# Reciprocal standard deviations moved from GpSimd to ScalarE, with four reorderings around them

### What is the reference?

```python
def _layernorm(x, axis=-1, eps=1e-05):
    ...
    return (x - m) / jnp.sqrt(v + eps)

x = L0_attn_x                                        # (4, 1024, 128)
# block 1 (192 inner channels)
x_inner, z = split(x @ W_in.T)
x_conv = silu(conv1d(x_inner, width 3, depthwise) + conv_b)
dt = softplus(x_conv @ dt_w.T + dt_b)
A_exp = exp(A * dt)
y = cumsum(x_conv * dt * A_exp, axis=1) * A_exp + x_conv * Dp
x = _layernorm(x + (y * silu(z)) @ W_out.T)
# block 2: 8 experts, the best two of a row weighted by their softmax scores, and a shared one
h = silu(x @ W1 + B1) * (x @ W3 + B3)
x = _layernorm(x + sum(c_e * (h_e @ W2_e + B2_e)) + shared(x))
```

### Which lines change?

ScalarE takes Ln of the variance plus eps, and Exp of -0.5 times that, for both normalisations. One set of tables that has both functions is loaded where the set for Exp was, and once more after ScalarE's last split. VectorE's additions of eps go, and its last stage takes the chunks two by two. The halo columns are projected into psDC in place of psDO, and the products of `steps_from_c` are ordered ahead of the wait for the last outer tap of AO. The four zero products behind the first projection go. GpSimd does its splits of w2 and of the later groups of w13 behind `decay_z`.

```diff
...
         y = sb("y", [P, 2, T])
-        minus_half = sb("minus_half", [P, NCH])
-        ve, ve2 = sb("ve", [P, NCH]), sb("ve2", [P, NCH])
+        eps = sb("eps", [P, 1])
+        log_var, log_var2 = sb("log_var", [P, NCH]), sb("log_var2", [P, NCH])
         r = sb("r", [P, NCH, P])
         stats, mv, rstd = sb("stats", [P, NCH, 6]), sb("mv", [P, NCH, 2]), sb("rstd", [P, NCH])
         x1T = sb("x1T", [P, T])
...
         psDF, psDO, psDC = psD[:, 0], psD[:, 1], psD[:, 2]
         own_sums = psD[:, 1:3]
         ps_dt = (psDF, psDC, psDO)
-        ps_halo = psDO[:, 0:4]
+        ps_halo = psDC[:, 0:4]
         ps_out, ps_turn = (psA[:, 0:HALF], psZA[:, 0:HALF]), (psC[:, 0:HALF], psZC[:, 0:HALF])
         ps_scores, ps_weights = psA[:, 0:NCH * NE], psDF
...
         x1_sums_done, x1_mean_ready, x1_rstd_ready = (sem(n) for n in (
             "x1_sums_done", "x1_mean_ready", "x1_rstd_ready"))
-        x1_var_ready, fin_var_ready = sem("x1_var_ready"), sem("fin_var_ready")
+        x1_log_ready, fin_log_ready = sem("x1_log_ready"), sem("fin_log_ready")
         x1_ready, x1_turned, x1_high, x1_copied, x1_low = (sem(n) for n in (
             "x1_ready", "x1_turned", "x1_high", "x1_copied", "x1_low"))
         scores_ready, scores_copied, shifted_ready, exps_ready, routing_steps = (sem(n) for n in (
...
                 pe.wait_ge(lead_loaded[0], 16)
                 project(psA[:, 0:T], win_a, x_front).then_inc(projected, 1)
-                keep_warm(psC, 4)
                 pe.wait_ge(lead_loaded[1], 16)
                 for n in range(2):
                     at = slice(n * HALF, (n + 1) * HALF)
...
                 pe.wait_ge(silu_done, 1)
                 step_from(psDF, DT_AA, AF, start=True)
                 pe.wait_ge(silu_done, 2)
+                steps_from_c()
                 pe.wait_ge(convolved, 10)
-                steps_from_c()
                 step_from(psDC, DT_CC, C, start=True)
                 pe.wait_ge(silu_done, 3)
                 steps_to_c()
...
                 if i == 1:
                     act.activation(x1h[:, at], ps_turn[i], ACT.Copy).then_inc(x1_high, 1)
+            def x1_inv_std(i):
+                at = slice(2 * i, 2 * i + 2)
+                act.wait_ge(x1_mean_ready, i + 1)
+                act.activation(log_var[:, at], mv[:, at, 1], ACT.Ln, bias=eps[:, 0:1]).then_inc(x1_log_ready, 1)
+                act.wait_ge(x1_log_ready, i + 1)
+                act.activation(rstd[:, at], log_var[:, at], ACT.Exp, scale=-0.5).then_inc(x1_rstd_ready, 1)
+
+            def sum_inv_std(i):
+                at = slice(2 * i, 2 * i + 2)
+                act.wait_ge(fin_mean_ready, i + 1)
+                act.activation(log_var2[:, at], mv2[:, at, 1], ACT.Ln, bias=eps[:, 0:1]).then_inc(fin_log_ready, 1)
+                act.wait_ge(fin_log_ready, i + 1)
+                act.activation(rstd2[:, at], log_var2[:, at], ACT.Exp, scale=-0.5).then_inc(fin_rstd_ready, 1)
+
             def exp_scores():
                 act.wait_ge(shifted_ready, 1)
                 act.activation(ex[:], shifted[:], ACT.Exp).then_inc(exps_ready, 1)
...
             high_w13(1)
             softplus(C)
             softplus(AO)
-            act.preload_act_table_set("exp_and_others")
+            act.preload_act_table_set("natural_log_exp_and_others")
             decay(C)
             decay(AF)
             decay(AO)
...
             high_w2(1)
             high_w2(2)
             split_b2()
+            x1_inv_std(0)
+            x1_inv_std(1)
             copy_x1(0)
             copy_x1(1)
             exp_scores()
...
             split_h(6)
             split_h(8)
             split_h(7)
+            act.preload_act_table_set("natural_log_exp_and_others")
+            sum_inv_std(0)
+            sum_inv_std(1)
         @block.vector
         def _(dve):
...
                 for c in (2 * i, 2 * i + 1):
                     last = dve.bn_aggr(mv[:, c], stats[:, c])
                 last.then_inc(x1_mean_ready, 1)
-                at = slice(2 * i, 2 * i + 2)
-                dve.wait_ge(x1_mean_ready, i + 1)
-                dve.tensor_scalar(ve[:, at], mv[:, at, 1], EPS, None, ALU.add).then_inc(x1_var_ready, 1)
             def norm_x1(i):
                 dve.wait_ge(x1_rstd_ready, i + 1)
...
                 for c in (2 * i, 2 * i + 1):
                     last = dve.bn_aggr(mv2[:, c], stats2[:, c])
                 last.then_inc(fin_mean_ready, 1)
-
-            def sum_var(i):
-                at = slice(2 * i, 2 * i + 2)
-                dve.wait_ge(fin_mean_ready, i + 1)
-                dve.tensor_scalar(ve2[:, at], mv2[:, at, 1], EPS, None, ALU.add).then_inc(fin_var_ready, 1)
             def norm_sum(i):
                 dve.wait_ge(fin_rstd_ready, i + 1)
...
             low_h(7)
             for i in range(2):
                 add_x1(i)
-            for c in range(3):
-                sum_stats(c)
-            sum_mean_var(0)
-            sum_stats(3)
-            sum_var(0)
-            sum_mean_var(1)
-            sum_var(1)
+            for i in range(2):
+                for c in (2 * i, 2 * i + 1):
+                    sum_stats(c)
+                sum_mean_var(i)
             for i in range(2):
                 norm_sum(i)
...
                 pool.memset(zeros[:], 0.0)
                 pool.memset(pick[:], 0.0)
                 pool.memset(comb[:], 0.0)
-                pool.memset(minus_half[:], -0.5)
+                pool.memset(eps[:], EPS)
                 pool.memset(group_keep[:], 1.0).then_inc(cleared, 1)
                 pool.wait_ge(cleared, 1)
                 pool.affine_select(out=ident[:], in_=ident[:], compare_op=ALU.not_equal, fill=1.0, base=0,
...
                 pool.wait_ge(z_silu_done, 2)
                 pool.tensor_tensor(decayed_z[:, t], ae[:, u], sz[:, t], ALU.mult).then_inc(decayed_z_ready, 1)
-            def split_first():
-
-                for loaded, raw, high, low, done in ((w13_loaded[0], w13_raw, w13_h, w13_l, w13_low),
-                                                     (w2_loaded, w2_raw, w2_h, w2_l, w2_low)):
-                    pool.wait_ge(loaded, 16)
-                    pool.tensor_copy(group(high, 0), group(raw, 0)).then_inc(first_high, 1)
-                    pool.wait_ge(first_high, 1 if raw is w13_raw else 2)
-                    pool.tensor_tensor(group(low, 0), group(raw, 0), group(high, 0).bitcast(F32),
-                                       ALU.subtract).then_inc(done, 1)
+            def split_w13_first():
+                pool.wait_ge(w13_loaded[0], 16)
+                pool.tensor_copy(group(w13_h, 0), group(w13_raw, 0)).then_inc(first_high, 1)
+                pool.wait_ge(first_high, 1)
+                pool.tensor_tensor(group(w13_l, 0), group(w13_raw, 0), group(w13_h, 0).bitcast(F32),
+                                   ALU.subtract).then_inc(w13_low, 1)
+
+            def split_w2_first():
+                pool.wait_ge(w2_loaded, 16)
+                pool.tensor_copy(group(w2_h, 0), group(w2_raw, 0)).then_inc(first_high, 1)
+                pool.wait_ge(first_high, 2)
+                pool.tensor_tensor(group(w2_l, 0), group(w2_raw, 0), group(w2_h, 0).bitcast(F32),
+                                   ALU.subtract).then_inc(w2_low, 1)
             def low_w13(g):
                 pool.wait_ge(w13_high, g)
...
                 pool.tensor_tensor(h_l[:, k], h[k], h_h[:, k].bitcast(F32),
                                    ALU.subtract).then_inc(hidden_low[k], 1)
-            def x1_inv_std(i):
-                at = slice(2 * i, 2 * i + 2)
-                pool.wait_ge(x1_var_ready, i + 1)
-                pool.tensor_tensor(rstd[:, at], ve[:, at], minus_half[:, at], ALU.pow).then_inc(x1_rstd_ready, 1)
-
-            def sum_inv_std(i):
-                at = slice(2 * i, 2 * i + 2)
-                pool.wait_ge(fin_var_ready, i + 1)
-                pool.tensor_tensor(rstd2[:, at], ve2[:, at], minus_half[:, at], ALU.pow).then_inc(fin_rstd_ready, 1)
-
             build_constants()
-            split_first()
-            low_w13(1)
+            split_w13_first()
             pool.wait_ge(gaps_cleared, 1)
             decay_z(1)
             decay_z(0)
+            low_w13(1)
+            split_w2_first()
+            low_w13(2)
             low_w2(1)
-            x1_inv_std(0)
-            x1_inv_std(1)
-            low_w13(2)
             low_b2()
             low_w2(2)
             for k in range(NX):
                 if k not in VECTOR_LOWS:
                     low_h(k)
-            sum_inv_std(0)
-            sum_inv_std(1)
 def kernel(**inputs):
...
```

### What does the profiler show before the change?

How to read it: one execution, slowest core, us unless ns; L and a number is a source line. 1 busy time by engine, 2 the same in 40 slices (tenths; PEclk the granted TensorE clock), 3 DMA queues, 4 the chain that set the end, 5 groups by cost and what they waited for, 6 DMA issues and landing times.

```text
span 59.8 us, 936 instructions; the slowest of 8 cores (58.6 to 59.8 us)
## 1 busy us (share of the span) xinstructions
PE 52.1 (87%) x320; PEld 42.4 (71%) x320; DVE 42.1 (70%) x104; ACT 30.3 (51%) x47; POOL 26.9 (45%) x36
## 2 busy tenths in 40 slices
PE   2999999969999999989989999999999999983000
PEld 2995674334569999979969877887889989961000
DVE  4004098998469599997875888866899699758730
ACT  5300529979979994000071697837892877100000
POOL 6895000899591598004599000002946548000800
PEclk9999999999999999999999999999999999999985
DMA  0799999960000000000000000000000000000032
GB/s 0 212 300 158 266 234 297 265 244 21 0 11 0 0 0 0 0 0 5 0 0 0 0 0 0 0 11 0 0 0 0 0 0 0 0 0 0 0 102 73
DMA packets 1987, 3.29 MB, mean 55 GB/s; under 512 B 192, under 2 KB 1216, under 8 KB 1984
## 3 DMA queue, kind: packets, MB, share of 16 engines
q1 hardware_dynamic: 1984, 3.25, 19.7%
HBM read 2.99 MB, written 0.26 MB: 54 GB/s over the span
## 4 chain that ended last, share of the span: by engine, by line
PE 41%; DVE 9%; POOL 2%; issue 1%; DVEq 1%
PE psD L226 5%; PE psD L224 5%; PE psD L225 4%; PE psC L226 2%; PE psC L224 2%; PE psZA L299 2%; PE psC L225 2%; DVE o_tm L786 2%; PE psA L348 2%; PE psZC L226 2%; PE psZC L225 2%; PE psZC L224 2%; PE psZA L348 2%; DVE stats L770 1%; POOL rstd L921 1%; DVE y L656 1%
## 5 line engine op out<-in xcount | busy, mean ns | idle before, releaser
L231 PEld LDWEIGHTS psC<-idle 128*128 128x128 f32 x60 | 7.3, 197 | 1.0 <-issue 1.0
L231 PE MATMUL psC<-idle 128*128 128x128 f32 x60 | 7.3, 278 | 0.0
L231 PE MATMUL psD<-idle 128*128 128x128 f32 x32 | 5.7, 353 | 1.1 <-DVE idle L576 1.1
L915 POOL TENSOR_TENSOR h_l<-conv,h_h 128x512 fp32r<-128x512 f32 x2 | 2.6, 1301 | 8.6 <-ACT h_h L523 8.6
L231 PEld LDWEIGHTS psD<-idle 128*128 128x128 f32 x32 | 5.4, 261 | 1.1 <-DVE idle L576 1.1
L516 ACT ACTIVATE s_act<-psD,lead 128x512 f32<-128x512 f32 x8 | 5.4, 686 | 1.1 <-PE psD L226 0.5
L892 POOL CAST w_h<-w_raw 128x768 fp32r<-128x768 f32 (+1 forms) x2 | 1.8, 895 | 5.3 <-DMA w_raw<-w_dram 5.3
L614 DVE TENSOR_TENSOR psD<-dt,xconv 128x512 f32<-128x512 f32 x3 | 3.0, 1036 | 1.5 <-ACT dt L477 1.5
L583 DVE SCALAR_TENSOR_TENSOR conv<-psA,lead,conv 128x511 f32<-128x511 f32 (+1 forms) x4 | 3.0, 748 | 1.5 <-ACT conv L462 1.5
L899 POOL TENSOR_TENSOR w_l<-w_raw,w_h 128x768 fp32r<-128x768 f32 x2 | 3.6, 1814 | 0.7 <-ACT w_h L485 0.7
L499 ACT ACTIVATE x1h<-psC 128x256 fp32r<-128x256 f32 x1 | 0.4, 385 | 7.0 <-PE psC L325 7.0
(11 more groups left out here) (200 smaller groups left out, 158.5 us busy)
## 6 DMA issues: line engine op xcount, KB each, us to landing
w_raw<-w_dram SPq DMA_DIRECT2D x3, 384.0 KB, 9.7
w_raw<-w_dram SPq DMA_DIRECT2D x1, 576.0 KB, 9.1
lead<-lead_dram SPq DMA_DIRECT2D x1, 352.0 KB, 3.1
lead<-lead_dram SPq DMA_DIRECT2D x1, 288.5 KB, 3.5
out_dram<-o_tm SPq DMA_DIRECT2D x2, 128.0 KB, 2.2
wdt_sb<-w_dt_dram SPq DMA_DIRECT2D x1, 224.0 KB, 5.4
wout_gate<-w_out_gate_dram SPq DMA_DIRECT2D x1, 132.0 KB, 5.9
wz_sb<-w_z_dram SPq DMA_DIRECT2D x1, 128.0 KB, 4.3
```

The costliest lines, as they stand in the source:

```text
L231: pe.matmul(dst[:, 0:P], idle[:], idle[:], start=True, stop=True)
L915: pool.tensor_tensor(h_l[:, k], h[k], h_h[:, k].bitcast(F32), ALU.subtract).then_inc(hidden_low[k], 1)
```

### What were the times without the change?

| | |
|---|---|
| median of 3 runs | 61.53 us (61.48 to 61.75) |
| the profiled execution's own time | 61.68 us |
| its span on the slowest core, core 3 | 59.8 us |
| spans of the eight cores | 58.6 to 59.8 us |
| TensorE busy | 52.1 us, 87% of the span |
| VectorE, ScalarE, GpSimd busy | 42.1, 30.3, 26.9 us |

### What was expected?

TensorE is busy 87% of the span but waits for VectorE and ScalarE in the first stage and for both normalisations. Gains of 0.55 + 0.28 + 0.55 = 1.4 us take 61.53 to 60.15; predicted 60.2 us, between 59.6 and 60.8.

### Did it help?

Change in run time: -2.9%.

| | before | after |
|---|---|---|
| median | 61.64 us (61.48 to 61.75, 4 runs) | 59.83 us (59.80 to 59.84, 4 runs) |
| ratio of the runs, 95% interval | | 0.9707 (0.968 to 0.9735) |
| time of the profiled execution | 61.68 us | 59.84 us |
| its span, slowest core | 59.8 us, core 3 | 58.1 us, core 5 |

The account below looks back on a forecast made before the run.

Parts of the forecast that it names:

- three removed waits: Waits in the first stage, between the blocks and at the end: 0.55 + 0.28 + 0.55 = 1.4 us.
- First stage: ScalarE loads its table and gives the decays, on which the running sums wait, about 0.55 us earlier.
- the term of 0.36 us for the third softplus: First stage: third softplus waited 0.36 us for TensorE's step products; with `steps_from_c` before the last tap that wait goes.
- The term for the four zero products: First stage: VectorE's taps of C waited 0.21 us for ScalarE's middle tap, behind the held-up projection; that wait goes.
- Between the blocks: Normalisation between the blocks: VectorE starts writing the second pair at about 29.56 in place of 29.84, 0.28 us earlier.
- The end: Last normalisation: with ScalarE the writing begins near 55.35 in place of 55.94, about 0.55 us; added table load falls in idle time.
- GpSimd's later splits: GpSimd's splits of weights, moved later, were claimed to have slack.
- The forecast's way to a slower kernel: Moved splits slow some eight VectorE operations of running sums and statistics: 3.7 us more, about 63.8 us; slower given 0.04.

### Why the prediction held, and where its terms were off

**The direction and the main cause.** The forecast was a gain of 1.4 us made of three removed waits; the time fell by 1.81 us, from 61.64 to 59.83. The main cause is the first stage: softplus no longer waits for TensorE's step products, and VectorE's taps no longer for the middle tap, so ScalarE's chain up to the table load for the decays got 0.88 us shorter, from 18.04 to 17.16 us. Next comes the last normalisation with 0.51 us. Both were shown by undoing them: with the step products of C back behind the wait for the last tap the kernel took 60.53 us, with the four zero products behind the first projection put back 60.32 us, and with the last power back on GpSimd 60.51 us. Of the forecast's terms the first stage gave 0.32 us more, and between the blocks 0.14 us less arrived than was forecast; that the two misses partly cancel in the sum is luck.

**First stage, forecast 0.55 us, measured 0.87.** The step that failed is the term of 0.36 us for the third softplus, taken from the idle time ahead of it. Two softplus that do not wait start 0.57 us apart though each lasts 0.69 us, because the second starts before the first has ended; with the wait they started 1.04 us apart. So the wait was worth 0.47 us, and the second softplus had 0.10 us more of the same kind. Putting that wait back alone moved the table load by 0.57 us. The term for the four zero products, 0.21 us, was 0.26 to 0.30 us for the same reason: the idle time ahead of an instruction is what is left after the overlap that it lost. The Trainium skill, "ScalarE: Activation LUTs", section "What ACT_TABLE_LOAD costs", says that back-to-back activations overlap by about 93 ns; the trace has 0.69 - 0.57 = 0.12 us.

**Between the blocks, forecast 0.28 us at VectorE.** VectorE gained 0.41 us, as its first pair of writings too no longer stands behind an addition of eps. That a gain of VectorE there reaches the end was the step that failed: of the 0.41 us, 0.13 reach TensorE's products for the second half of expert 0. Eight zero products, left as they were, hold the transposes until 28.76 us, while the first chunk is ready at about 28.3. With four of them the transposes start at 28.30 us and those products 0.21 us earlier; the kernel took 59.66 us, with an interval of its ratio that overlaps that of the changed kernel.

**The end, forecast 0.55 us, measured 0.51.** GpSimd's two powers took 1.34 us; Ln and Exp of a pair take 0.30 and 0.20 us, those of the first pair run under VectorE's statistics of the second, those of the second under the writing of the first, and the added table load of 1.28 us lies under TensorE's last products. This step held.

**GpSimd's later splits, forecast to have slack.** They do, in the changed kernel. The forecast's way to a slower kernel, that the splits slow the running sums and statistics, did not come: beside a split two scans keep their 1.39 us, a gate its 0.69 and two writings their 0.70 to 0.73 us; each of these has an operand in PSUM. The price put on it rested on a misreading, too: the two products that took 2.32 us together in the kernel before were not slowed alike to 1.16 us. The first took 1.72 us and ended 0.56 us behind GpSimd's split, the second 0.69 us with no split beside it. The same fear was right elsewhere. With the power between the blocks back on GpSimd, and the splits queued behind it, the splits reached into the routing and the kernel took 61.88 us, all the gain gone. So moving that power off GpSimd is worth 0.13 us at TensorE, but the late splits lean on it: in the changed kernel they end at 29.2 us, and the routing's first step with two operands in SBUF comes at 32.13. Splitting the gain among the parts is therefore not unique, and no run has that power and the splits in their old places together. With the old order of the splits alone put back the kernel took 59.97 us, 0.14 us more and hardly beyond its noise; on three of the eight cores the first decay product then started 0.26 to 0.33 us later behind the table load.

**What is left over.** The last writing starts 1.52 us earlier in the trace, and the time fell by 1.81 us. From the end of that writing to the end of the span it was 59.8 - 57.32 = 2.48 us before and 58.1 - 55.81 = 2.29 us after, in the two executions shown. This stretch differs as much between the cores of one execution: before, core 1 ended its writing at 57.28 us and its span was 59.5 us, 2.2 us. So the 0.19 us is not shown to come from the change, and the cause of the rest up to 0.29 stays open. The three runs with one part undone that came out clearly slower lost 0.49 to 0.70 us by the medians, where their traces show 0.27 to 0.57. By the profiled executions themselves, against 59.84 us, the two agree better: with the zero products put back 60.08 us, 0.24 more, and the last writing 0.24 us later; with the last power back 60.47 us, 0.63 more, and 0.61 us later. With the wait for the last tap put back it is 60.62 us, 0.78 more, and 0.54 us later, and the stretch behind the writing was 58.8 - 56.35 = 2.45 us there. The spread among executions stays outside every reading here.

### What carries over to other kernels?

Price a wait by the distance between starts with and without it, not by the idle time ahead of the instruction: on an engine whose instructions overlap, the idle time is too small, as here 0.36 us for a wait of 0.47. After a fill-in of zero products the gain of a faster neighbour ends at the fill-in, so shorten it along with the wait that it fills. When work is moved later on GpSimd, look up every VectorE instruction of two SBUF operands in the new stretch, small ones above all: here one of 0.16 us waited out GpSimd and took 1.39.

### What did the runs show of the hardware?

With the power between the blocks back on GpSimd, two VectorE instructions with two operands in SBUF did not run beside GpSimd's splits; they ended as GpSimd ended. A subtraction over 32 columns took 1.01 us and a comparison of 4 columns 1.39 us, in place of 0.19 and 0.16. A comparison of 32 columns between them, begun at 33.20 us as GpSimd passed from one instruction to the next, kept its 0.18 us, and a search for maxima with one such operand kept its 0.38 us for four under a split. The Trainium skill, "SBUF — State Buffer", section "Who interferes with whom", says that an instruction of VectorE with two SBUF inputs contends with one of GpSimd that reads SBUF, that this contention is an exclusive lock, and that the order of issue decides who blocks. The trace agrees with the lock: the comparison's 1.39 us stand against the 1.37 us from its start to the end of GpSimd's last split, 33.67 + 1.00 - 33.30. The order of the recorded starts alone does not explain it: that split began 0.37 us behind the comparison and still went ahead of it.

The time at which a core's weights arrive differs within one execution: with GpSimd's old order, the rest of its first split began at 10.77 us on core 0 and at 12.05 us on core 2. A collision can thus hit some cores only, and the slowest core decides.
